# Operand rows dimension-major, another projection order, head outputs copied by ScalarE, and denominators on 16 rows

**Profiler page.** How to read it: one execution, slowest core, us unless ns; L and a number is a source line. 1 busy time by engine, 2 the same in 40 slices (tenths; PEclk the granted TensorE clock), 3 DMA queues, 4 the chain that set the end, 5 groups by cost and what they waited for, 6 DMA issues and landing times.

```text
span 5068.7 us, 92352 instructions
## 1 busy us (share of the span) xinstructions
PE 4281.1 (84%) x25473; PEld 1835.6 (36%) x25473; DVE 3789.8 (75%) x6667; ACT 2698.4 (53%) x3690; POOL 1810.1 (36%) x2881
## 2 busy tenths in 40 slices
PE   2799999788879999877977999978796899996979
PEld 1222222356522222244641222225563222222656
DVE  6699998573469999666338999958544899994843
ACT  2278888322238888822233888872223588885222
POOL 0144444431014444543002444444201344444510
PEclk7699999899869999988986999999897799998989
DMA  4411111100131111010022111100003111111000
GB/s 121 149 37 56 56 57 35 37 0 11 61 129 55 55 55 55 22 37 0 17 99 90 57 58 57 56 32 13 1 25 124 70 55 55 55 55 40 0 1 17
DMA packets 134397, 254.29 MB, mean 50 GB/s; under 512 B 21152, under 2 KB 92720, under 8 KB 131376
## 3 DMA queue, kind: packets, MB, share of 16 engines
q1 hardware_dynamic: 133936, 248.72, 14.2%
HBM read 179.46 MB, written 72.35 MB: 50 GB/s over the span
## 4 chain that ended last, share of the span: by engine, by line
DVE 36%; PE 34%; issue 18%; DMA 3%; POOL 3%; SPq 3%; DVEq 2%; ACT 2%; POOLq 0%; PEldq 0%; ACTq 0%
DVE arena L717 23%; PE ps L763 7%; PE ps L1516 4%; PE ps L702 3%; PE ps L699 3%; PE ps L1496 2%; DVE arena L226 2%; DMA arena<-inv_dram 2%; PE ps L1357 1%; DMA qk_rows<-arena 1%; PE ps L1375 1%; DVE arena L217 1%; DVE arena L227 1%; PE ps L1366 1%; PE ps L1520 1%
## 5 line engine op out<-in xcount | busy, mean ns | idle before, releaser
L717 DVE TENSOR_REDUCE arena<-ps 128x1 f32<-128x512 f32 x4096 | 2549.3, 683 | 54.9 <-PE ps L702 24.5
L838 ACT ACTIVATE arena<-ps 128x1024 f32<-128x1024 f32 x2048 | 1981.9, 1024 | 414.7 <-PE ps L746 229.2
L763 PE MATMUL ps<-arena 128*32 128x512 f32 x8192 | 1095.5, 607 | 45.3 <-POOL arena L870 25.0
L699 PE MATMUL ps<-arena 48*128 48x512 f16 (+3 forms) x2560 | 882.1, 364 | 94.5 <-DMA arena<-qk_rows 28.8
L702 PE MATMUL ps<-arena 48*128 48x512 f16 (+3 forms) x2304 | 809.1, 366 | 117.6 <-DVE arena L717 81.6
L868 POOL TENSOR_TENSOR arena<-arena,mask 128x128 f32<-128x128 f32 x1024 | 466.4, 456 | 1139.2 <-ACT arena L838 1127.8
L702 PEld LDWEIGHTS ps<-arena 48*128 48x128 f16 x2304 | 217.3, 95 | 935.2 <-DVE arena L717 896.6
L746 PE MATMUL ps<-arena 49*128 49x512 f16 (+3 forms) x2304 | 537.9, 345 | 7.6 <-ACT arena L838 6.5
L750 PE MATMUL ps<-arena 49*128 49x512 f16 (+3 forms) x2560 | 528.8, 349 | 8.3 <-ACT arena L838 7.6
L870 POOL TENSOR_TENSOR arena<-arena 128x128 f32<-128x128 f32 x1024 | 464.6, 454 | 80.3
L699 PEld LDWEIGHTS ps<-arena 48*128 48x128 f16 x2560 | 226.6, 94 | 704.5 <-DVE arena L717 655.9
(11 more groups left out here) (176 smaller groups left out, 4826.6 us busy)
## 6 DMA issues: line engine op xcount, KB each, us to landing
arena<-qk_rows SPq DMA_DIRECT2D x512, 256.0 KB
qk_rows<-arena SPq DMA_DIRECT2D x192, 256.0 KB, 3.6
X<-in_L_attn_x SPq DMA_DIRECT2D x16, 512.0 KB, 4.0
arena<-in_decay SPq DMA_DIRECT2D x4, 2048.0 KB, 8.8
num_dram<-osb SPq DMA_DIRECT2D x256, 32.0 KB
arena<-num_dram SPq DMA_DIRECT2D x4, 2048.0 KB
arena<-inv_dram SPq DMA_DIRECT2D x8, 1024.0 KB
out_x<-arena SPq DMA_DIRECT2D x64, 128.0 KB, 1.7
```

The lines of the kernel that those rows point to most:

```text
L699: last = nc.tensor.matmul(bank[:, 0:edge], rows_of(s[QF], c, slice(P * qb, P * (qb + 1))), rows_of(s[KR], c, slice(c * CH, c * CH + edge)) ...
L717: nc.vector.tensor_reduce(mx4[:, h % 2, qb, c:c + 1], ps[:, bank_of(*use), :], AX, ALU.max).then_inc(mx_read, 1)
L763: last = nc.tensor.matmul(ps[32 * c:32 * c + 32, 7, :], vst[h % SETS][:, kb, :], prob[kb % 2][:, c * CH:(c + 1) * CH], start=(kb == 0), st ...
L838: nc.scalar.activation(prob[kb % 2][:, half * 2 * CH:(half + 1) * 2 * CH], ps[:, 2 * half:2 * half + 2, :].rearrange("p a n -> p (a n)"), ...
```

**Starting point.**

- Time, median of 3 runs: 5067.61 us (5066.61 to 5069.01)
- Profiled execution: its time, its span: 5070.49 us, 5068.7 us
- Mean granted TensorE clock: 0.919
- Busy in the span: TensorE, VectorE, ScalarE, GpSimd: 84%, 75%, 53%, 36%
- Heads, 300 to 320 us: TensorE, VectorE, ScalarE busy: 18.59, 19.81, 16.41 us of 20
- Projection, 180 to 200 us: the same: 7.78, 12.25, 4.88 us of 20
- FP4 net, 980 to 1000 us: the same: 19.36, 18.14, 4.82 us of 20
- FP4 net, 1060 to 1080 us: the same: 18.87, 17.88, 4.85 us of 20

**Task.**

```python
xn = _layernorm(x)
q = xn @ Wq                                  # 16 heads of 16
latent = (xn @ Wk + xn @ Wv) @ W_down_kv     # 64 wide
k_rec, v_rec = latent @ W_up_k, latent @ W_up_v
scores = (qh @ kh.T) / 16 * exp(-1e-4 * abs(i - j))
out = softmax(scores) @ vh
x = x + out @ Wo + ffn0(xn)                  # ffn0: blockwise FP4 rounding
```

**Patch.** Operand rows are laid out with the head's dimension outermost and the part inside, and 48 rows are loaded in place of 64; the row of ones that the fourth part held is loaded straight into the operand tiles. The projection computes queries first, then latents, then the first half's keys, and in the second half one pair of value tiles after each product; there GpSimd takes both low parts, and the first head's maxima come after all products. ScalarE copies a head's output and sums it in one instruction. Denominators are stored on 16 rows a head, loaded in four chunks of 512 positions with the numerators, and inverted in place, 128 x 1024 elements a chunk. One meeting is gone, and the tile loop is unrolled four times in place of two.

```diff
-PARTS = 4
+PARTS = 3
...
             for i in range(NC):
                 queries_or_keys(i)
-            pe.wait_ge(lat_done, b * NC + NC)
-            for i in range(NC, HALF + 2):
+            for c in range(NC):
+                latent(c)
+            for i in range(NC, HALF):
                 queries_or_keys(i)
-            for t in range(NT):
-                if t >= 2:
-                    pe.wait_ge(v_done, b * NT + (t - 1))
-                nc.tensor.matmul(ps[:, 2 + t % 2, 0:D], latT[0:DL, t * P:(t + 1) * P], wuv[:],
-                                 start=True, stop=True).then_inc(v_ready, 1)
-            pe.wait_ge(v_done, b * NT + NT)
-            for i in range(HALF + 2, len(QK)):
+            for i in range(HALF, len(QK)):
                 queries_or_keys(i)
-                if i == FIRST:
-                    pe.wait_ge(f_ready, b * NP + 2 * HALF)
-                    pe.wait_ge(opnd_loaded[0], (set_uses(b, 0) + 1) * LOADS_A_HEAD)
-                if i >= FIRST:
-                    first_maxima_tensor(pe, b, i - FIRST)
-            for pair in range(len(QK) - FIRST, QB_PAIRS):
-                first_maxima_tensor(pe, b, pair)
+                values_of(i - HALF)
+            pe.wait_ge(opnd_loaded[0], (set_uses(b, 0) + 1) * LOADS_A_HEAD)
+            for qb in range(NT):
+                for c in range(NC):
+                    maxima_tensor(pe, b, 0, qb, c)
...
         def proj_pool(g, b):
-            for j in range(0, NP, 2):
-                g.wait_ge(high_ready, b * NP + (j + 1))
-                low_part(nc.gpsimd, j).then_inc(low_pool, 1)
+            for j in range(NP):
+                if j % 2 == 0 or j >= 2 * HALF:
+                    g.wait_ge(high_ready, b * NP + (j + 1))
+                    low_part(nc.gpsimd, j).then_inc(low_pool, 1)
...
         def proj_sync(sp, b):
-            sp.wait_ge(rows_filled, 4 * 16)
-            for i in range(len(QK)):
+            for j in range(SETS):
+                for x in (KF, KR):
+                    for base in (0, TILE):
+                        sp.dma_start(sets[j][x][base + ROWS:base + ROWS + 1, :], ones_d).then_inc(ones_loaded, 16)
+            for i in range(HALF):
                 store_parts(sp, b, i)
-                if i == HALF:
-                    for a in range(PB):
-                        sp.wait_ge(part_stored[a], (b * (len(QK) // PB) + HALF // PB) * PARTS_STORED)
-                if i >= HALF and i % 2 == 0 and (i - HALF) // 2 < SETS:
-                    load_head(sp, b, (i - HALF) // 2)
+            for a in range(PB):
+                sp.wait_ge(part_stored[a], (b * (len(QK) // PB) + HALF // PB) * PARTS_STORED)
+            load_head(sp, b, 0)
+            for i in range(HALF, len(QK)):
+                store_parts(sp, b, i)
+                if i % 4 == 3:
+                    load_head(sp, b, (i - HALF) // 4 + 1)
...
         def heads_vector(v, b):
-            def out(h):
-                n = b * H + h
-                v.wait_ge(pv_done, (n + 1) * NT + 2)
-                v.wait_ge(o_stored, (n + 1) * OST)
-                v.wait_ge(o_summed, n + (b + 1))
-                nc.vector.tensor_copy(osb[:], ps[:, 7, :]).then_inc(o_ready, 1)
...
         def heads_scalar(a, b):
-            def sum_out(n, slot):
-
-                a.wait_ge(o_ready, n + 1)
-                nc.scalar.activation(ojunk[:], osb[:], ACT.Copy, accum_out=osum[:, slot:slot + 1]).then_inc(o_summed, 1)
+            def out(h):
+
+                a.wait_ge(pv_done, (b * H + h + 1) * NT + 2)
+                a.wait_ge(o_stored, (b * H + h + 1) * OST)
+                nc.scalar.activation(osb[:], ps[:, 7, :], ACT.Copy, accum_out=osum[:, h:h + 1]).then_inc(o_ready, 1)
...
-                    if kb == 4:
-                        sum_out(n, h)
-            sum_out(b * H + H, H)
+                        if h and kb == 1 and half == 0:
+                            out(h - 1)
+            out(H - 1)
...
+                    rows = qk_rows[kind, sg, :, h * DH:(h + 1) * DH, :].rearrange("a p n -> p a n")
                     for base in (0, TILE):
-                        sp.dma_start(sets[j][tiles[sg]][base:base + TILE, :], qk_rows[kind, sg, :, h * DH:(h + 1) * DH, :])\
-                            .then_inc(opnd_loaded[j], 16)
+                        sp.dma_start(sets[j][tiles[sg]][base:base + ROWS, :], rows).then_inc(opnd_loaded[j], 16)
...
         def ratio_sync(sp, b):
-            flat = lambda t: t.rearrange("h (a n) -> (h a) n", a=P // H)
-            sp.dma_start(den1, flat(den_dram)).then_inc(den_loaded, 16)
-            sp.dma_start(attnT, num_dram.rearrange("(k p) n -> p k n", p=P)).then_inc(nd_loaded, 16)
-            sp.wait_ge(recip_done, b + 1)
-            settle(sp)
-            sp.dma_start(flat(inv_dram), den1).then_inc(inv_stored, 16)
-            sp.wait_ge(inv_stored, b * 16 + 16)
-            settle(sp)
-            heads = H // KT
-            for k in range(KT):
-                sp.dma_start(den[:, k, :], inv_dram[k * heads:(k + 1) * heads, :]
-                             .rearrange("h (o n) -> h o n", o=1).to_broadcast([heads, DH, S])).then_inc(nd_loaded, 16)
-
-        def ratio_vector(v, b):
-            v.wait_ge(den_loaded, (b + 1) * 16)
-            nc.vector.reciprocal(den1, den1).then_inc(recip_done, 1)
+            for c in range(NC):
+                cols = slice(c * CH, (c + 1) * CH)
+                for i, part_of in ((1, den), (0, attnT)):
+                    sp.dma_start(part_of[:, :, cols], nd_dram[i, :, cols].rearrange("(k p) n -> p k n", p=P))\
+                        .then_inc(nd_loaded, 16)
+                sp.wait_ge(nd_loaded, (b * NC + c + 1) * 32)
+
+        def ratio_vector(v, b, c):
+            cols = bass.ds(c * CH, CH)
+            v.wait_ge(nd_loaded, (b * NC + c + 1) * 32)
+            nc.vector.reciprocal(den[:, :, cols], den[:, :, cols]).then_inc(recip_done, 1)
...
-            ratio_vector(v, b)
+            ratio_vector(v, b, 0)
             front(2, 0)
             back(0, 0)
             settle(v)
-            with v.Fori(0, NT // 2 - 2) as i:
-                step(i * 2 + 1, 1)
-                step(i * 2 + 2, 0)
+            with v.Fori(0, NT // 4 - 1) as i:
+                ratio_vector(v, b, i + 1)
+                for u in range(1, 5):
+                    step(i * 4 + u, u % 2)
```

More of the change, by code:

```diff
@@ L91, in program @@
         qk_rows = nc.dram_tensor("qk_rows", (2, 2, PARTS, D, S), fp16, kind="Internal").ap()
-        num_dram = nc.dram_tensor("num_dram", (D, S), fp32, kind="Internal").ap()
+        nd_dram = nc.dram_tensor("nd_dram", (2, D, S), fp32, kind="Internal").ap()
         qk_raw = nc.dram_tensor("qk_raw", (2, D, S), fp32, kind="Internal").ap()
-        den_dram = nc.dram_tensor("den_dram", (H, S), fp32, kind="Internal").ap()
-        inv_dram = nc.dram_tensor("inv_dram", (H, S), fp32, kind="Internal").ap()
         wq0 = sb("wq0", [P, KT, D])
@@ L128, in program @@
         osb = sb("osb", [P, CH])
-        osum = sb("osum", [P, H + 1])
-        ojunk = sb("ojunk", [P, CH])
+        osum = sb("osum", [P, H])
+        fmore = sb("fmore", [P, CH])
         plain = sb("plain", [1, 1], mybir.dt.int32)
@@ L150, in program @@
         vec = sem("vec_chain")
-        rows_filled = sem("rows_filled")
         names = {}
@@ L320, in setup_sync @@
             assert n[0] <= LOADS
-            for kind in range(2):
-                for sg in range(2):
-                    sp.dma_start(qk_rows[kind, sg, PARTS - 1], ones_d.to_broadcast([D, S])).then_inc(rows_filled, 16)
             return n[0]
@@ L484, in program @@
         PB = 4
-        f_t = [carve(CH), ojunk[:], xn[:].rearrange("p a n -> p (a n)")]
+        f_t = [carve(CH), fmore[:], xn[:].rearrange("p a n -> p (a n)")]
         assert used[0] <= VALS + NT * D + 2 * S + 2 * CH + SETS * NT * 32
@@ L497, in program @@
         HALF = len(QK) // 2
-        QB_PAIRS = NT // 2
-        FIRST = len(QK) - 3
+        LOWS = HALF + 2 * HALF
         def qk_bank(i):
@@ L514, in queries_or_keys @@
                 else:
+                    if i < HALF:
+                        pe.wait_ge(lat_done, b * NC + (c + 1))
                     last = nc.tensor.matmul(qk_bank(i), wuk[:, m * P:(m + 1) * P], latT[0:DL, cols],
@@ L517, in queries_or_keys, with latent @@
                 last.then_inc(qk_ready, 1)
-            for c in range(NC):
-                if c >= 2:
-                    pe.wait_ge(lat_done, b * NC + (c - 1))
+            def latent(c):
                 for k in range(KT):
-                    last = nc.tensor.matmul(ps[0:DL, c % 2, :], wlat[:, k, :], xnT[:, k, c * CH:(c + 1) * CH],
+                    last = nc.tensor.matmul(ps[0:DL, c, :], wlat[:, k, :], xnT[:, k, c * CH:(c + 1) * CH],
                                             start=(k == 0), stop=(k == KT - 1))
@@ L525, in proj_tensor, with values_of @@
                 last.then_inc(lat_ready, 1)
+            def values_of(pair):
+                if pair:
```

(186 more changed lines are left out.)

**Outcome.** The kernel needs nearly the same time, 0.26% less.

The kernel takes 5052.76 us (5050.15 to 5062.83) beside 5066.61 us (5064.19 to 5073.39) before, 13 runs each in turn: a ratio of 0.9974, with a 95% interval of 0.9965 to 0.9982. That is faster by 13.9 us; 72 us were forecast. The profiled execution spans 5052.4 us, at a mean granted TensorE clock of 0.926 (0.919 before).

What follows compares the result with a forecast made beforehand. It took VectorE to bound the attention heads and waits to bound the projection; 9 + 17 - 8 = 18 us a batch, 72 in four, gave about 4995 us, with a range of 4930 to 5065.

Steps and rivals of the forecast that it cites:

- 17 us gained in the projection: Projection, bound by waits, not work: of waits of 43.8 us together, 17 us a batch were counted as gained.
- 8 us lost where the denominators are inverted: Denominators and tile loop: 17 us of reciprocals against about 8 us and 1 us given back, a loss of 8 us.
- the term of the heads: Attention heads: moving 16 copies of 683 ns to ScalarE takes 10.9 us a batch off VectorE; 9 us counted.
- ScalarE standing between the value products: Seam of two heads: ScalarE now stands between their value products, so 9 us were counted of 10.9.
- the opening wait: Start of the projection: 12.59 us of issue, latent products included; queries first lets VectorE start some 4 us earlier.
- the value tiles' 18.29 us: Projection: 16 value tiles go between TensorE and ScalarE for 18.29 us; value pairs would run beneath the second half.
- a quarter fewer rows: Loads of operand rows: they lose a quarter of their rows, counted within the projection's 17 us.
- 8 us of round trip: Denominators: the ratio's round trip goes, with GpSimd's late multiplication and a short reciprocal of 1.75 us; about 8 us back.
- 17 us of reciprocals: Tile loop: four reciprocals of 1,024 elements, about 7 us each; the first hides, 17 of 21 us counted for three.
- The dropped meeting: Denominators' path: dropping the meeting gives back 1 us a batch.

**Why the prediction was wrong.**

It forecast 4995 us from three terms a batch: 9 us gained by taking the head copies from VectorE, 17 us gained in the projection, and 8 us lost where the denominators are inverted. Measured were 5052.76 us, 13.9 less than before in place of 72: about 3 us a batch came where 18 were forecast, and the term of the heads alone is 16 us off. The projection, 6 us better than forecast, is what left the kernel faster at all.

**Main cause of the measured outcome.** A gain of 92 us in the projection is nearly cancelled by two losses: about 30 us from where ScalarE's copy stands, and about 52 us from the denominators' new path. Each was shown by a run: the projection part alone on the kernel before takes 4974.27 us (beside 5065.98); the changed kernel with the copy back on VectorE takes 5023.1 us; the changed kernel with the old denominators takes 5000.89 us. By their ratios to the kernel before, -1.87% + 0.63% + 1.06% gives -0.18% where -0.26% was measured (0.9965 to 0.9982), so the parts add up within their intervals.

**The heads: the step that failed.** The prediction said that VectorE bounds the heads and that its copies of 683 ns can be subtracted. VectorE does bound them, but the copy also hands PSUM bank 7 to the next head. On ScalarE it stood behind an exponential of 1.02 us, so the next head's value product began 0.60 us later, counted from that exponential's start; TensorE held the value product 0.95 us and, with it, the matmuls for the maxima behind it, and VectorE idled some 1.03 us at the seam of two heads (over 0.9 us at 56 of the 60 seams, at none before), more than the copy had cost it. The heads went from 612.1 to 619.2 us a batch, where 9 us less were forecast. With ScalarE's copy moved ahead of that one exponential the heads take 604.8 us and the kernel 4992.0: 7.3 us a batch under the kernel before, close to the forecast 9. So the work was counted nearly rightly; the moment of the handover was left out of the sum. The prediction did name ScalarE standing between the value products, and gave it less than 2 us of 10.9.

**The projection: right, and under-sized.** 17 us were forecast, 23.2 came. Queries first shortened the opening wait by 7.5 us (some 4 were forecast) and the value tiles' 18.29 us went, as argued; 6.5 us of waiting for the latents is new. All products were done 33.1 us earlier, and the first head's maxima, which now start only behind them, took 9.9 of that back. What was missed is the layout. The prediction saw only that a quarter fewer rows are loaded. In fact, one head's loads, 21.6 to 23.2 us in the kernel before, took 7.5 to 8.7: share of the DMA engines 28.7% then, 99.7% now. Loading part by part again, with the smaller number of rows kept, took 21.8 to 23.0 us a head and cost 13.8 us a batch, because the second half's stores stand behind these loads; so the rows saved shortened no load by themselves. The other 9.4 us were not taken apart. The Trainium skill, "DMA: Bandwidth & Descriptors", section "Rules for kernel authors", says that an outermost dimension of fewer than 16 confines a whole transfer to at most that many engines. The shares here agree: a head's loads in 3 blocks (part by part again), 4 (before) and 16 (after) used 19.1%, 28.7% (with other transfers) and 99.7% of 16 engines.

**The denominators: sized rightly in the loop.** The prediction set 8 us of round trip given back against 17 us of reciprocals, a loss of 9 in the loop. Measured: 10.0 us longer, 205.2 in place of 195.2, which are 10.1 given back and 20.1 lost, since with reciprocals of 8 columns only (the other denominators left uninverted) the loop took 185.1 us. Most of the 25.2 us that the four reciprocals of 6.55 us take beyond that short form was paid. What the 10.1 us owe to the round trip and what to the loop unrolled four times was not taken apart. TensorE's clock fell as well. The granted clock (the column after POOL) and busy times from 980 to 1080 us, before, after and with short reciprocals:

```profile
980.00:1080.00 100.00, 95.38 (x384) 63.14 (x383) 90.13 (x161) 23.47 (x59) 53.54 (x59) 1.00 0.00 0
```

```profile
980.00:1080.00 100.00, 86.55 (x338) 57.06 (x337) 92.19 (x146) 21.34 (x53) 48.70 (x51) 0.95 0.00 0
```

```profile
980.00:1080.00 100.00, 94.76 (x385) 63.16 (x386) 87.77 (x155) 21.79 (x54) 52.58 (x54) 1.00 0.00 0
```

TensorE does less beside the long reciprocals, 86.55 us of 100 in place of 95.38, and the mean granted clock of the stretch is 0.95 of its 2.4 GHz, so part of it ran at the lower level of 1.2. How much of the loss is the clock's alone was not tried.

**The dropped meeting: the sign was wrong, the size small.** 1 us was counted as gained; the stretch from the last value product to the loop grew by 2.5 us. The store of 2 blocks of 16 rows lands 4.9 us after its issue, where the two stores of the kernel before landed after 0.9, and the meeting waits for it. With each chunk stored in two transfers the stretch is 8.1 us and the kernel takes 5044.29 us. That is no shorter than the 8.0 us with the meeting, so no gain from dropping it shows.

**What to carry to other kernels.**

An instruction on the bounding engine is worth its length only if what it releases is released no later: when a copy moves to another engine, find who waits for the buffer it frees, and where in the new engine's line the copy will stand. Lay out a transfer so that its outermost dimension spreads over all DMA engines, above all when other transfers queue behind it. Trading a round trip through DRAM for more elements in place pays only if the operation is cheap per element, so price it on the engine that bounds the loop.

**What the runs showed of the hardware that was not expected.**

- A transfer's shape set how many DMA engines moved it: with an outermost dimension of 3, 4 and 16, head loads used 19.1%, 28.7% (other transfers included) and 99.7% of 16 engines. A store of 2 x 16 rows of 2 KB was slow: four such stores, 128 packets, moved at 44 GB/s (262,144 bytes in 5.9 us).
- VectorE's reciprocal takes 253 ns for 16 elements a partition, 1753 for 256 and 6553 for 1024: 6.25 ns an element from 256 on ((6553 - 1753) / 768), where a copy of 512 elements took 683 ns in all.
- ScalarE's sum beside a copy costs a further instruction of 0.20 us in its line.
